# Layer 0's neighbour sums as three fp32r products of high and low parts, both halves of a slice together

**Trace summary.** One profiled execution on the slowest core, in us unless ns is written; L12 is line 12 of the kernel. 1 busy time (PEld: TensorE's weight loads), 2 busy tenths in 40 slices (PEclk: granted clock), 3 DMA queues, 4 the chain that ended last, 5 costly groups with the idle time before them and its releaser, 6 DMA issues.

```text
span 743.4 us, 8882 instructions
## 1 busy us (share of the span) xinstructions
PE 659.1 (89%) x2985; PEld 448.3 (60%) x2985; DVE 563.5 (76%) x1328; ACT 385.5 (52%) x634; POOL 71.6 (10%) x81
## 2 busy tenths in 40 slices
PE   2999999999958698999889999999999059996897
PEld 1755764479955446997544444444443048885897
DVE  6522356976874889761789999999999999988762
ACT  4473146944663743543687988883000726566200
POOL 0400000003126000000000000000000044450000
PEclk9999999999998899999999999999999569999999
DMA  8510000001000000000000010000000020000001
GB/s 318 206 23 1 0 30 1 0 0 37 30 33 8 0 1 1 2 2 1 0 1 0 0 43 0 1 0 0 1 0 0 14 76 1 0 1 0 1 30 46
DMA packets 13979, 16.97 MB, mean 23 GB/s; under 512 B 3962, under 2 KB 12578, under 8 KB 13932
## 3 DMA queue, kind: packets, MB, share of 16 engines
q1 hardware_dynamic: 13244, 16.00, 6.4%
q10 hardware_dynamic: 688, 0.39, 0.2%
HBM read 13.62 MB, written 2.77 MB: 22 GB/s over the span
## 4 chain that ended last, share of the span: by engine, by line
PE 48%; DVE 39%; ACT 7%; issue 4%; DMA 1%; POOL 0%; DVEq 0%; ACTq 0%; POOLq 0%
PE ps L525 32%; DVE xres L1542 13%; PE ps L915 4%; PE ps L760 3%; DVE cand L1712 3%; DVE probs L1513 2%; PE ps L922 2%; PE ps L563 2%; DVE cand L1503 2%; DVE gT L1723 2%; DVE xres L1707 1%; PE ps L660 1%; ACT probs L1122 1%; DVE probs_parts L1430 1%; ACT h L971 1%
## 5 line engine op out<-in xcount | busy, mean ns | idle before, releaser
L525 PE MATMUL ps<-wide,adjT 128*128 128x512 f32 (+3 forms) x242 | 105.7, 592 | 0.0
L525 PE MATMUL ps<-adjT,h 128*128 128x512 f32 (+3 forms) x264 | 101.4, 542 | 1.8 <-DVE probs L1513 1.8
L1542 DVE SCALAR_TENSOR_TENSOR xres<-probs,stat 128x1354 f32<-128x1354 f32 x65 | 101.4, 1625 | 0.0
L525 PEld LDWEIGHTS ps<-wide,adjT 128*128 128x128 f32 (+3 forms) x242 | 45.0, 186 | 58.9 <-issue 58.9
L525 PEld LDWEIGHTS ps<-adjT,h 128*128 128x128 f32 (+1 forms) x264 | 49.4, 189 | 49.8 <-issue 40.4
L525 PE MATMUL ps<-h,gT 128*128 128x257 f32 (+3 forms) x242 | 56.3, 389 | 1.5 <-ACT gT L1188 0.8
L1142 ACT ACTIVATE waste<-probs,stat 128x1354 bf16<-128x1354 f32 (+2 forms) x34 | 45.1, 1326 | 15.4 <-DVE stat L1538 14.5
L525 PEld LDWEIGHTS ps<-h,gT 128*128 128x128 f32 (+3 forms) x242 | 45.3, 191 | 10.1 <-ACT gT L1188 1.6
L525 PE MATMUL ps<-wb,hT 128*128 128x256 f32 (+5 forms) x176 | 42.0, 393 | 7.0 <-ACT hT L1000 6.1
L525 PE MATMUL ps<-wide_parts,gT_parts 128*128 128x256 f32 (+3 forms) x242 | 44.2, 284 | 1.0 <-ACT gT_parts L1182 1.0
L525 PEld LDWEIGHTS ps<-wb,hT 128*128 128x128 f32 (+1 forms) x176 | 33.1, 191 | 16.1 <-ACT hT L1000 6.8
(11 more groups left out here) (301 smaller groups left out, 1400.6 us busy)
## 6 DMA issues: line engine op xcount, KB each, us to landing
probs<-in_adj SPq DMA_DIRECT2D x10, 677.0 KB, 14.9
wb<-in_L_gnn_U SPq DMA_DIRECT2D x6, 256.0 KB, 2.9
x_rows<-wide SPq DMA_DIRECT2D x10, 128.0 KB
wide<-x_rows SPq DMA_DIRECT2D x1, 1280.0 KB
out_rows<-xres SPq DMA_DIRECT2D x10, 128.0 KB
xres<-in_x SPq DMA_DIRECT2D x2, 512.0 KB, 5.6
probs<-in_adj SPq DMA_DIRECT2D x1, 391.4 KB
wb<-in_L_gnn_weight ACTq DMA_DIRECT2D x1, 256.0 KB, 4.5
```

What stands on the lines that cost most here:

```text
L525: last = pe.matmul(dst, lhsT, rhs, start=(k == 0), stop=(k == len(pairs) - 1))
L1542: c.lag(V.scalar_tensor_tensor(dumps[t % 2], probs[:, t, :], limit[:, t:t + 1], probs[:, t, :], ALU.is_ge, ALU.mult, accum_out=S["mass"][: ...
```

**Old kernel.**

- time, median of 3 runs: 746.41 us (746.16 to 746.89)
- the profiled execution: its own time: 745.39 us
- its span in the trace: 743.4 us
- TensorE busy: 659.1 us (89%)
- VectorE busy: 563.5 us (76%)
- ScalarE busy: 385.5 us (52%)
- GpSimd busy: 71.6 us (10%)
- chain that ended last: PE 48%, DVE 39%, ACT 7%, issue 4%

**Task.**

```python
h = jnp.maximum(_layernorm(x, axis=-1), 0.0)
# layer 0
e1 = jnp.matmul(adj, h)                       # the neighbour sums
e2 = e1 * (learnable_diag_1 + 1.0)
x = x + jnp.matmul(h - e2, weight) + bias
# layer 1 begins
h = jnp.maximum(_layernorm(x, axis=-1), 0.0)
hh = h @ W_sa
type_sum = adj @ h
```

**Modification.** The six fp32 sums become three fp32r products each. GpSimd makes the high part of h (a copy rounded to fp32r) and the low part (h minus the high part), tile by tile. For each slice and each tile jt, ScalarE copies the slice of the turned adjacency rounded into a ring of four places, VectorE subtracts that from the slice into a second ring of four, and TensorE adds six matmuls: high h and low h times high, then high h times low, for both halves of the features. ScalarE's row sums are put between its cuts, one after every second cut. The group 2 turning now comes behind the whole of slice 0, and the other steps on all engines are put in a new order. Tiles 0 and 1 of layer 1's product use banks 6 and 7.

```diff
@@ -89,7 +89,7 @@
         probs, probs_parts = shared("probs", [P, NT, N], "probs_parts")
         wide, wide_parts = shared("wide", [P, 5676], "wide_parts")
         xres, scratch_parts = shared("xres", [P, NT, D], "scratch_parts")
-        h_wide = sb("h", [P, NT, D + 1])
+        h_wide, h_parts = shared("h", [P, NT, D + 1], "h_parts")
         h = h_wide[:, :, 0:D]
         y, y_parts = shared("y", [P, NT, D], "y_parts")
         hT = sb("hT", [P, C, N])
@@ -125,6 +125,10 @@
         mixed = h1
         hh_high = wide_parts[:, NT * (D + 2):2 * NT * (D + 2)].rearrange("p (t n) -> p t n", n=D + 2)
         hh_low = y_parts[:].rearrange("p (t n) -> p t n", t=NT)
+        l0_high = wide_parts[:, NT * (D + 2):NT * (2 * D + 2)].rearrange("p (t n) -> p t n", n=D)
+        l0_low = h_parts[:].rearrange("p (t n) -> p t n", n=D + 1)[:, :, 0:D]
+        cut_high = gT_parts[:, 0:4 * BANK].rearrange("p (s n) -> p s n", s=4)
+        cut_low = y_parts[:, C * D:C * D + 4 * BANK].rearrange("p (s n) -> p s n", s=4)
         attn_ring = gT_parts[:].rearrange("p (s t n) -> p s t n", s=2, t=NT)
         w_hh, w_xb = wb2[:, :, 0:D + 4], wb2[:, :, D + 4:2 * D + 6]
         fb = wide[:, 0:NT * 2 * D].rearrange("p (t n) -> p t n", n=2 * D)
...
@@ -341,7 +348,7 @@
         Q_BANKS, K_BANKS = (4, 6, 2), (5, 7, 3)
         L0_BANKS = (0, 1, 2, 3, 0, 1, 2, 3, 0, 1, 0)
         SX_BANKS = (1, 6, 2, 3, 4, 5)
-        HH_BANKS = (2, 3, 2, 3, 2, 3, 1, 2, 3, 1, 2)
+        HH_BANKS = (6, 7, 2, 3, 2, 3, 1, 2, 3, 1, 2)
         V3_BANKS = (0, 1, 2, 3, 5, 6, 0, 1, 2, 3, 5)
         PARTS = (range(0, 4), range(4, 8), range(8, NT - 1), range(NT - 1, NT))
         ROOTS = [(1, PARTS[0]), (1, PARTS[1]), (2, PARTS[0]), (2, PARTS[1]), (1, PARTS[2]), (1, PARTS[3]), (2, PARTS[2]),
@@ -469,7 +476,15 @@
             ch.tell(nc.gpsimd.affine_select(out=ident[:], in_=ident[:], compare_op=ALU.not_equal, fill=1.0,
                                             base=0, pattern=[[-1, P]], channel_multiplier=1), ident_ready)
             ch.tell(nc.gpsimd.memset(h_wide[:, :, D:D + 1], 1.0), unit_set)
-            ch.tell(nc.gpsimd.tensor_copy(hh_high[:, :, D:D + 2], h_wide[:, :, D:D + 1].broadcast_to([P, NT, 2])), ones_set)
+
+            for g, group in enumerate(GROUPS):
+                for t in group:
+                    r = rows(t)
+                    pool.wait_ge(h_ready, t + 1)
+                    ch.link(nc.gpsimd.tensor_copy(l0_high[0:r, t, :], h[0:r, t, :]))
+                    pool.wait_ge(rows_turned, C * (g + 1))
+                    ch.tell(nc.gpsimd.tensor_tensor(l0_low[0:r, t, :], h[0:r, t, :], l0_high[0:r, t, :], ALU.subtract),
+                            rows_cut)
 
             pool.wait_ge(l0_in, 16 * 3)
             pool.wait_ge(h_ready, NT)
@@ -477,6 +492,8 @@
                 r = rows(t)
                 ch.tell(nc.gpsimd.tensor_tensor(xres[0:r, t, :], xres[0:r, t, :], rowv[0:r, 0, :], ALU.add),
                         bias_added)
+            pool.wait_ge(cut_used, len(SLICES) * NT)
+            ch.tell(nc.gpsimd.tensor_copy(hh_high[:, :, D:D + 2], h_wide[:, :, D:D + 1].broadcast_to([P, NT, 2])), ones_set)
 
             pool.wait_ge(xb_taken, NT)
             pool.wait_ge(attn_ready, NT)
@@ -570,17 +587,30 @@
                 return product(bank(b, P, n), [(src[0:rows(jt), jt, c * P:(c + 1) * P], adjT[0:rows(jt), jt, s:s + n])
                                                for jt in range(NT)])
 
-            def layer0_sums(k, c):
-
-                even, odd = turned_so_far(k + 1)
-                pe.wait_ge(adjT_ready, even)
-                pe.wait_ge(adjT_ready_too, odd)
+            def layer0_sums(k, jts=range(NT)):
+
+                n = SLICES[k][1]
+                if k == 1:
+                    pe.wait_ge(wsaT_ready, 1)
                 if k == 2:
                     pe.wait_ge(u_ready, 2)
                     pe.wait_ge(wlr_ready, 1)
-                if k == 1 and c == 1:
-                    pe.wait_ge(wsaT_ready, 1)
-                sums_turned(4 + 2 * (k % 2) + c, h, c, k).then_inc(e1_made, 1)
+                for jt in jts:
+                    p, q = NT * k + jt, rows(jt)
+                    if k == 0:
+                        pe.wait_ge(rows_cut, jt + 1)
+                    high, low = cut_high[0:q, p % 4, 0:n], cut_low[0:q, p % 4, 0:n]
+                    places = [bank(4 + 2 * (k % 2) + c, P, n) for c in range(C)]
+                    pe.wait_ge(cut_high_ready, p + 1)
+                    for c in range(C):
+                        some = slice(c * P, (c + 1) * P)
+                        pe.matmul(places[c], l0_high[0:q, jt, some], high, start=(jt == 0), stop=False)
+                        pe.matmul(places[c], l0_low[0:q, jt, some], high, start=False, stop=False)
+                    pe.wait_ge(cut_low_ready, p + 1)
+                    for c in range(C):
+                        last = pe.matmul(places[c], l0_high[0:q, jt, c * P:(c + 1) * P], low, start=False,
+                                         stop=(jt == NT - 1))
+                    last.then_inc(cut_used, 1)
 
             def layer0_rows(g):
@@ -601,6 +631,8 @@
 
                 group = GROUPS[g]
                 pe.wait_ge(hh_taken, group[-1] + 1)
+                if g == 0:
+                    pe.wait_ge(hh_split, 2)
                 for q, t in enumerate(group):
                     r = rows(t)
                     last = pe.transpose(bank(turn_bank(1, g, 0), P, r, q * P),
@@ -613,29 +645,27 @@
                     r, b = rows(t), HH_BANKS[t]
                     if t == tiles[0]:
                         pe.wait_ge(hT_ready, 6 + 2 * (t // 4) + 2)
-                    if t < 2:
+                    if t == 2:
                         pe.wait_ge(l0_taken, 8)
                     elif t == 4:
                         pe.wait_ge(hh_split, 3)
                     elif t == 5:
                         pe.wait_ge(hh_split, 4)
-                    elif t >= 7 or t < 4:
-                        pe.wait_ge(hh_split, t - 2 if t >= 7 else t - 1)
+                    elif t >= 7:
+                        pe.wait_ge(hh_split, t - 2)
                     product(bank(b, r, D + 4), [(hT[:, c, t * P:t * P + r], w_hh[:, c, :]) for c in range(C)]
                             ).then_inc(hh_made, 1)
 
             turn_adj(0)
             turn_adj(1)
             pe.wait_ge(hT_ready, 6)
-            layer0_sums(0, 0)
+            layer0_sums(0)
             turn_adj(2)
-            layer0_sums(0, 1)
             pe.wait_ge(l1_in, 16 * 11)
             for e in range(C):
                 for c in range(C):
                     last = pe.transpose(bank(7, P, P, e * D + c * P), w_hh[:, c, e * P:(e + 1) * P], ident[:])
             last.then_inc(wsa_turned, 1)
-            layer0_sums(1, 0)
             pe.wait_ge(l0_in, 16 * 3)
             layer0_rows(0)
             pe.wait_ge(wsaT_ready, 1)
@@ -643,11 +673,12 @@
                 last = product(bank(4, P, 2, 2 * c),
                                [(wsaT[:, e, c * P:(c + 1) * P], cols[:, 2 * e:2 * e + 2]) for e in range(C)])
             last.then_inc(wlr_made, 1)
-            layer0_sums(1, 1)
-            layer0_sums(2, 0)
+            layer0_sums(1)
+            layer0_sums(2, range(6))
+            pe.wait_ge(u_ready, 4)
+            turn_rows(1, 0, h1)
+            layer0_sums(2, range(6, NT))
             layer0_rows(1)
-            turn_rows(1, 0, h1)
-            layer0_sums(2, 1)
             layer1_rows(GROUPS[0])
             layer0_rows(2)
             spread_left(0)
@@ -1013,8 +1044,9 @@
 
             for g in range(len(GROUPS)):
                 norm_rows(g, h, xres, ACT.Relu, h_ready)
-            for g, group in enumerate(GROUPS):
-                w = width(group)
+            def take_adj(g):
+
+                w = width(GROUPS[g])
                 for jt in range(NT):
                     n = NT * g + jt
                     if n % 2 == 0:
@@ -1022,10 +1054,33 @@
                         act.wait_ge(adj_turned, n + 1)
                         ch.tell(nc.scalar.activation(adjT[0:r, jt, g * BANK:g * BANK + w], ps[0:r, n % 4, 0:w],
                                                      ACT.Copy, accum_out=S[f"col{g}"][0:r, jt:jt + 1]), adjT_ready)
-            for t in range(NT):
-                r = rows(t)
-                ch.tell(nc.scalar.activation(waste[0:r, :], probs[0:r, t, :], ACT.Copy,
-                                             accum_out=S["rowsum"][0:r, t:t + 1]), rowsum_ready)
+
+            def cut_adj(first, stop):
+
+                for p in range(first, stop):
+                    k, jt = divmod(p, NT)
+                    s, n = SLICES[k]
+                    r = rows(jt)
+                    if p % 2:
+                        act.wait_ge(adjT_ready_too, p // 2 + 1)
+                    if p >= 4:
+                        act.wait_ge(cut_used, p - 3)
+                    ch.tell(nc.scalar.copy(cut_high[0:r, p % 4, 0:n], adjT[0:r, jt, s:s + n]), cut_high_ready)
```

(47 more changed lines are left out.)

**Estimate beforehand.** TensorE was taken as the limit from 28 to 119 us; at most 10 us saved, 5 to 6 left after slice 2, about 3 given back, so 746.4 - 2.3 = 744.1 us, range 741.3 to 747.0.

**Effect.** The kernel needs nearly the same time, 0.35% more.

With the change the kernel takes 748.26 us (median of 20 runs, 746.28 to 750.22), against 745.70 us before (20 runs, 743.59 to 748.34). The ratio is 1.0035, with a 95% interval of 1.0025 to 1.0046: slower by 0.35%. The profiled execution has a span of 747.0 us (before 743.4).

A forecast was written before the change was run, and what follows sets the result against it.

The forecast's parts named there:

- At most 10 us come off TensorE.: Sums of all three slices: about 50 us in fp32 fall to about 40.5 us with fp32r matmuls.
- Slice 0 starts about 1.2 us late: Start of slice 0's sums: TensorE waits for ScalarE's first cut, about 1.2 us.
- TensorE waits about 2 us until slice 0 is folded into hT.: Behind the turning of group 2: no sum is left to fill in, so TensorE waits about 2 us.
- A row sum (...) after every second cut makes a pair of cuts 2.76 us, exactly TensorE's pace: ScalarE feeding the sums: cuts of about 0.60 us plus a 1.33 us row sum and accumulator read leave no slack.
- the norm rows cost about 1.5 us: Slice 1: ScalarE's four norm rows, 0.60 us each, sit between cuts and cost about 1.5 us.
- 5 to 6: End of slice 2: 5 to 6 us of the saving are left after the late start, fold wait and norm rows.
- The last layer 0 tile, which waits for VectorE behind them: After slice 2: last in a formerly hidden chain of VectorE's layer 0 outputs, ScalarE's norm and layer 1 high parts.
- it gives back about 3 us: After slice 2: the serial chain over VectorE and ScalarE, hidden before, takes back about 3 us.
- first matmul of the next stage at about 98.9 us: First matmul of layer 1's first sums (L660): at about 98.9 us, against 101.21 us before.
- From there everything follows TensorE as before, so 2.3 us stay.: From layer 1's first sums to the kernel's end: the 2.3 us lead is kept, 746.4 to 744.1 us.
- The way to slower that was named: Cuts and subtracts on the same SBUF rows: 0.3 us more per cut, about 6 us lost, 750 us; slower had 0.14.

**Why the prediction was wrong.**

The prediction was 744.1 us (741.3 to 747.0), faster; the kernel before takes 745.70 us, the changed one 748.26 us, ratio 1.0035 (1.0025 to 1.0046).

**Main cause.** The change has two parts with opposite signs, and the order of the work costs more than the arithmetic saves. With the new order and the old fp32 sums the kernel took 754.83 us, 1.25% more than before; a repeat of the changed kernel beside it 747.98 us, 0.39% more. So, by the ratios and 745 us, the three fp32r products are worth 0.86% or 6.4 us in this order, and the order costs 1.25% or 9.3 us. In its trace the order is 6.7 us late at the first sums of layer 1: 1.6 us waiting until slice 0 is folded into hT, 3.8 us waiting for a PSUM bank, and 1.3 us of half clock behind that (3.54 us for a tile and twelve transposes that take 2.26 at full clock).

Two edits take back more than the whole loss. First, in the changed kernel TensorE stands idle for 3.94 us ahead of layer 0's last tile, whose PSUM bank VectorE frees only behind its layer 1 splits, and for some 6.8 us from the end of that gap its granted clock is 0.50 (1.2 GHz instead of 2.4). A free bank for that tile, with the first layer 1 sums waiting for no more than they need, brings the kernel to 745.11 us, ratio 1.0003. Second, ScalarE's row sums stand between the cuts that feed slice 1. This is a loss that only the fp32r products have: with the old sums in the same order slice 1 has no wait. Six of the row sums moved behind the last cut bring 745.83 us, ratio 1.0011. Both edits together give 742.89 us, ratio 0.9977 (0.9962 to 0.9992).

**"At most 10 us come off TensorE."** Right as a bound: the trace shows 43.3 us of sums instead of 50.2, 6.9 us less. In the kernel with both edits slice 1 (the second 512 columns) takes 1.40 us per tile, against 1.38 predicted.

**"Slice 0 starts about 1.2 us late", "TensorE waits about 2 us until slice 0 is folded into hT."** Nearly right: the waits are 1.14 and 1.58 us, and the first product starts 1.5 us later than before (31.89 against 30.40 us).

**"A row sum (...) after every second cut makes a pair of cuts 2.76 us, exactly TensorE's pace"; the norm rows cost about 1.5 us.** The mechanism was right and the size somewhat small. In slice 0 a pair of cuts with its row sum takes exactly 2.76 us (33.89 to 36.65). In slice 1 the norm comes on top, with its rows and with 1.37 us in which ScalarE waits for VectorE's statistics, and there is no slack for it: 2.0 us are lost by the trace and 2.1 us by the medians (1.0039 against 1.0011). With the six row sums gone the norm rows cause no wait. The sums took 43.3 us, where the prediction's 40.5 and 1.5 us make 42.0. When TensorE had finished the sums and the four tiles of layer 0 that go with them, it was 3.5 us ahead of the kernel before (89.3 against 92.8 us), not 5 to 6. The prediction's own terms, 50 less 40.5, 1.2, 2 and 1.5, leave 4.8 us and not 5 to 6.

**"The last layer 0 tile, which waits for VectorE behind them": "it gives back about 3 us", first matmul of the next stage at about 98.9 us.** This is the step that failed most. The path was the right one, and the tile did wait for it; but the stretch gave back 5.7 us, from 3.5 us ahead to 2.2 us behind. The wait was larger than counted, and the clock behind it was put at nothing. TensorE has nothing to do for 3.94 us, and behind that the clock is halved: the tile and twelve transposes take 4.34 us instead of 2.26, and the first eight matmuls of the next stage 0.7 us more. That stage began at 103.4 us. With the same wait but eight useless products in it, the clock stayed at 1.00 and the stage began at 101.0 us; the kernel took 746.16 us, ratio 1.0021 (1.0004 to 1.0038). The Trainium skill, in "TensorE: Matmul & The Clock Gate", section "HAM oscillation — how this bites in real kernels", describes a clock that falls to half behind idle stretches between bursts of matmuls; the trace agrees, 1.00 before the gap and 0.50 behind it. With the 2.1 and 0.7 us of half clock added, the forecast would have been 746.9 us and no longer faster.

**"From there everything follows TensorE as before, so 2.3 us stay."** The sign was wrong from the start, and the lag grew a little: 2.2 us at 103 us, 2.9 us when ScalarE begins layer 1's scores (122.0 against 119.1 us), 3.6 us at the end. In the repeat it was 2.0 us at the scores and 2.8 us at the end. The part behind 220 us is another half-clock stretch, longer in the profiled execution after than in the one before; no run tells whether the change has a part in that. Nor do traces and medians meet everywhere: with the useless products the scores start 0.2 us earlier than before the change, and the median is still 0.2% longer. So what the kernels lose or gain behind 119 us stays open. Up to there the traces show 7.0 us of the order's 9.3, and 4.1 to 5.0 us of the products' 6.4.

**The way to slower that was named**, cuts and subtracts that slow each other, was not it. Cuts kept their 0.62 us. Only VectorE's first subtracts were slow, while GpSimd worked beside them.

The account up to the next stage, in us: sums -6.9, first cut +1.1, fold +1.6, bank +3.9, half clock +2.1, which is +1.8 of the 2.2 observed.

**What to carry to other kernels.**

When a stage on the bounding engine gets shorter, look for the serial chain over the other engines behind it, and for the buffer whose release stands last in an engine's program: order and banks that were hidden by the long stage become gaps. Price a gap on TensorE with the clock behind it, by a row of the same matmul at either level, and not by its length alone. And when a change mixes a cheaper operation with a new order, time each alone where it can be done: here they were 6.4 us saved and 9.3 us lost, and the sum of them hid both.

**What the runs showed of the hardware.**

A gap of 3.8 to 3.9 us on TensorE went with a half clock in each of the four profiled executions that had it (in the repeat of the changed kernel it fell while the gap still lasted); a gap of 2.1 us was followed by one in the kernel with both edits and not in the kernel with the free bank alone. When the gap was filled with useless products, the clock stayed at 1.00. How long the clock stays down differs too: about 6.8 us in the changed kernel, about 3.4 us with six row sums moved behind the cuts, with the same 3.94 us gap. So one profiled execution gives such a price only roughly.

VectorE's subtract of two SBUF tiles of 512 columns took 1.03 us and, in the next pair, 1.21 us while GpSimd was adding the bias (until 36.5 us), and 0.71 us behind it. First GpSimd, then VectorE, in the timeline of the changed kernel:

```profile
29.88 6.60 POOL L493 TENSOR_TENSOR xres<-xres,rowv 128x256 f32<-128x256 f32 x7
```

```profile
31.85 2.07 DVE L1421 TENSOR_TENSOR y_parts<-adjT,gT_parts 128x512 fp32r<-128x512 f32 x2 [0.28 <-ACT gT_parts L1068]
34.61 2.42 DVE L1421 TENSOR_TENSOR y_parts<-adjT,gT_parts 128x512 fp32r<-128x512 f32 x2 [0.69 <-ACT gT_parts L1068]
37.36 1.42 DVE L1421 TENSOR_TENSOR y_parts<-adjT,gT_parts 128x512 fp32r<-128x512 f32 x2 [0.33 <-ACT gT_parts L1068]
```

The Trainium skill, in "SBUF — State Buffer", section "SBUF: two separate sides", has the two engines share a port pair that an operation with two SBUF inputs on VectorE contends for. The trace agrees with contention, 0.3 to 0.5 us per subtract. It cost TensorE about 0.3 us here: the third tile of slice 0 takes 1.73 us, the next one 1.40 (34.78, 36.51 and 37.91 us).
